# Cross-attention and a routed feed-forward layer: h kept in PSUM, token passes sized by chunk, empty blocks left out, loads reordered

**Trace summary.** One profiled execution on the slowest core, in us unless ns is written; L12 is line 12 of the kernel. 1 busy time (PEld: TensorE's weight loads), 2 busy tenths in 40 slices (PEclk: granted clock), 3 DMA queues, 4 the chain that ended last, 5 costly groups with the idle time before them and its releaser, 6 DMA issues.

```text
span 244.5 us, 4108 instructions
## 1 busy us (share of the span) xinstructions
PE 193.4 (79%) x1368; PEld 177.3 (73%) x1368; DVE 141.0 (58%) x369; ACT 117.0 (48%) x259; POOL 144.9 (59%) x151
## 2 busy tenths in 40 slices
PE   7699999977776749999779929796866998999500
PEld 4466998955765649999779829796856997999400
DVE  2667899856493294445393794368295539644200
ACT  2258776862401634267558614764842665415000
POOL 3003099691647994170997996398898389431220
PEclk9899999997596597999999997999995899999955
DMA  6998112847502108720065065019201200100010
GB/s 182 350 399 323 49 44 86 276 178 249 206 0 66 52 0 319 236 75 23 5 241 214 13 257 193 17 28 363 90 0 42 59 5 0 44 27 25 16 37 4
DMA packets 12094, 29.31 MB, mean 120 GB/s; under 512 B 2184, under 2 KB 8857, under 8 KB 11030
## 3 DMA queue, kind: packets, MB, share of 16 engines
q1 hardware_dynamic: 6320, 20.20, 22.9%
q0 software_dynamic: 2304, 4.86, 6.5%
q10 hardware_dynamic: 3430, 3.74, 4.7%
HBM read 24.59 MB, written 4.85 MB: 120 GB/s over the span
## 4 chain that ended last, share of the span: by engine, by line
PE 58%; DVE 13%; DMA 9%; issue 7%; POOL 5%; ACT 2%; SPq 1%; ACTq 1%; POOLq 0%; DVEq 0%
PE ps L977 28%; PE ps L1007 16%; DVE hT L1280 5%; DMA raw_gu<-in_Wgu 4%; PE ps L791 3%; DVE hT L1278 3%; DMA both<-in_ctxT 3%; POOL wgu L460 3%; PE ps L967 2%; DMA xin<-x_rows,table 2%; POOL wd L469 2%; PE ps L873 2%; DVE A L1270 1%; PE ps L832 1%; PE ps L852 1%
## 5 line engine op out<-in xcount | busy, mean ns | idle before, releaser
L977 PE MATMUL ps<-xhT,wgu 128*128 128x336 f32 (+1 forms) x528 | 82.5, 317 | 22.5 <-DVE A L1270 17.1
L977 PEld LDWEIGHTS ps<-xhT,wgu 128*128 128x128 f32 x528 | 78.7, 204 | 25.6 <-DVE A L1270 18.6
L460 POOL TENSOR_TENSOR wgu<-raw_gu,wgu 128x352 fp32r<-128x352 f32 (+1 forms) x28 | 52.9, 1925 | 23.1 <-ACT wgu L623 23.1
L1007 PE MATMUL ps<-wd,hT 128*128 128x256 f32 (+1 forms) x340 | 41.9, 282 | 0.0
L523 POOL DMA_INDIRECT out<-xin,table x24 | 24.1, 1002 | 28.9 <-DVE xin L1287 23.2
L1007 PEld LDWEIGHTS ps<-wd,hT 128*128 128x128 f32 (+1 forms) x340 | 40.4, 180 | 0.0
L1270 DVE TENSOR_TENSOR A<-V,ps 128x256 f32<-128x256 f32 (+1 forms) x40 | 18.4, 460 | 25.8 <-ACT V L707 11.6
L515 POOL DMA_INDIRECT xin<-x_rows,table x24 | 23.9, 995 | 10.1 <-issue 6.9
L717 ACT ACTIVATE hT<-A 128x256 fp32r<-128x256 f32 (+1 forms) x40 | 17.8, 446 | 23.5 <-DVE A L1270 22.8
L707 ACT ACTIVATE V<-ps 128x256 f32<-128x256 f32 (+1 forms) x40 | 16.7, 418 | 25.8 <-PE ps L977 21.0
L1278 DVE TENSOR_TENSOR hT<-A,hT 128x256 fp32r<-128x256 f32 (+1 forms) x40 | 28.0, 700 | 1.0
(11 more groups left out here) (139 smaller groups left out, 246.6 us busy)
## 6 DMA issues: line engine op xcount, KB each, us to landing
raw_gu<-in_Wgu SPq DMA_DIRECT2D x8, 1408.0 KB, 9.4
both<-in_Wd SPq DMA_DIRECT2D x8, 640.0 KB, 3.9
x_rows<-x ACTq DMA_DIRECT2D x8, 256.0 KB, 3.0
xin<-in_x SPq DMA_DIRECT2D x7, 256.0 KB, 10.2
both<-in_WdL SPq DMA_DIRECT2D x16, 64.0 KB, 4.3
both<-in_ctxT ACTq DMA_DIRECT2D x2, 480.0 KB, 8.7
xin<-x_rows,table POOLq DMA_INDIRECT x24, 3.0
out<-xin,table POOLq DMA_INDIRECT x24
```

The lines of the kernel that those rows point to most:

```text
L460: pool.tensor_tensor(lo[where], raw[where], hi[where].bitcast(F32), ALU.subtract)
L977: last = pe.matmul(ps[:, bank, 0:n], weights(j, w_part, c, i, kind), xhT[:, j % 2, x_part, c, 0:n], start=(c == 0 and (w_part, x_part) == ...
L1007: last = pe.matmul(y_of(k, size), hT[:, h_part, some], wd[:, j % SPLIT, i, w_part, :], start=(s == 0 and n == 0 and k % 2 == 0), stop=(s = ...
```

**Old kernel.**

| what | before |
|---|---|
| median of three runs | 248.45 us |
| the profiled execution's own time | 246.21 us |
| its span in the trace | 244.5 us |
| TensorE busy | 193.4 us, 79% of the span |
| VectorE busy | 141.0 us, 58% |
| ScalarE busy | 117.0 us, 48% |
| GpSimd busy | 144.9 us, 59% |

**Reference program.**

```
x = x + tanh(g_x) * cross_attention(layernorm(x), ctx)      # 8 x 256 tokens of 256, 120 context rows each
h = layernorm(x)
e = argmax(h @ router_w.T)                                  # one of 8 experts for each token
y = (silu(h @ gate_w[e].T) * (h @ up_w[e].T)) @ down_w[e].T # 704 inner columns
x = x + tanh(g_f) * y
```

**Modification.**

- h is written over the up product in PSUM; `hm` is gone. `high_h` and `low_h` read it there. The up products use three banks in turn, and wait for `low_h` of three chunks before; the gate products wait for silu alone.
- A pass takes 256, 272 or 336 tokens. TensorE branches at each of the six chunks of an expert, ScalarE in five places, VectorE in two; the counts are loaded one expert ahead.
- The third block (gather, normalization, transposes, copies, down products, scatter) stands in branches of its own, and is skipped where an expert has at most 256 tokens.
- The next expert's gate and up weights are loaded ahead of this one's down weights; ScalarE splits the two kinds at different places; GpSimd scatters expert j-1 ahead of the gather for j+2, where it scattered j behind it.
- Seven bf16 matmuls whose result nobody reads stand ahead of the first score weights.

```diff
-FEW = 2 * P
+SIZES = (2 * P, 2 * P + 16, G)
...
-        def either(eng, name, j, run):
...
+        def sized(eng, name, n_tokens, run):
...
+            with eng.If(n_tokens > SIZES[0]):
+                with eng.If(n_tokens > SIZES[1]):
+                    run(SIZES[2])
+                    eng.sem_inc(idle, 1)
+                with eng.Else():
+                    run(SIZES[1])
+                    eng.sem_inc(idle, 1)
             with eng.Else():
...
+                run(SIZES[0])
+                eng.sem_inc(idle, 1)
+
+        def third(eng, name, n_tokens, run, left_out=None):
...
+            with eng.If(n_tokens > SIZES[0]):
+                run()
+                eng.sem_inc(idle, 1)
+            with eng.Else():
+                if left_out is not None:
+                    left_out()
+                eng.sem_inc(idle, 1)
...
         def up_bank(q):
-            return 2 * (q % 2) + 1
+            return (1, 3, 7)[q % 3]
...
+            load_gu(1, Wgu[1])
             for e in range(1, E):
-                load_gu(e, Wgu[e])
+                if e + 1 < E:
+                    load_gu(e + 1, Wgu[e + 1])
                 load_d(e, Wd[e], WdL[e])
...
             for j in range(E):
+                if j:
+                    scatter(j - 1)
                 if j + AHEAD < E:
                     gather(j + AHEAD)
...
-                scatter(j)
+            scatter(E - 1)
...
                 if i < CI - 1:
-                    act.activation(hT[:, 2 * i, 0:n], hm[:, q % 3, 0:n], ACT.Copy).then_inc(a_hT, 1)
...
+                    act.activation(hT[:, 2 * i, 0:n], ps[:, up_bank(q), 0:n], ACT.Copy).then_inc(a_hT, 1)
...
             query_bias()
+            for _ in range(7):
+                pe.matmul(ps[:, 7, 0:2 * H], quiet[:, 0:P], quiet[:], start=True, stop=True)
             score_weights(0)
...
+            def up(j, s, n):
+                q = CI * j + s
+                i = chunk(q)
+                if q >= 2:
+                    pe.wait_ge(a_sg, q - 1)
+                if i < CI - 1:
+                    product(j, i, 0, gate_bank(q), n).then_inc(t_gu, 1)
+                    if q >= 3:
+                        pe.wait_ge(v_hT, q - 2)
+                    product(j, i, 1, up_bank(q), n).then_inc(t_gu, 1)
...
+                for s in range(CI):
+                    sized(pe, "pe", sizes[j], lambda n: up(j, s, n))
+                sizes.append(count(pe, j + 2))
+                if j + 1 < E:
+                    turn_x(j + 1, sizes[j + 1])
+                down(j, sizes[j])
...
+                up = ps[:, up_bank(q), 0:n]
                 if chunk(q) < CI - 1:
-                    dve.tensor_tensor(hm[:, q % 3, 0:n], sg[:, q % 2, 0:n], ps[:, up_bank(q), 0:n], ALU.mult).then_inc(v_h, 1)
+                    dve.tensor_tensor(up, sg[:, q % 2, 0:n], up, ALU.mult).then_inc(v_h, 1)
...
             def low_h(q, n):
                 i = chunk(q)
                 dve.wait_ge(a_hT, q + 1)
+                h = ps[:, up_bank(q), 0:n]
                 if i < CI - 1:
-                    dve.tensor_tensor(hT[:, 2 * i + 1, 0:n], hm[:, q % 3, 0:n], hT[:, 2 * i, 0:n].bitcast(F32), ALU.subtract).then_inc(v_hT, 1)
+                    dve.tensor_tensor(hT[:, 2 * i + 1, 0:n], h, hT[:, 2 * i, 0:n].bitcast(F32), ALU.subtract).then_inc(v_hT, 1)
```

More of the change, by code:

```diff
@@ L266, in flamingo_moe @@
         d_wq = [sem(f"d_wq{c}") for c in range(C)]
-        d_gu, d_d = [sem(f"d_gu{j}") for j in range(NP)], [sem(f"d_d{j}") for j in range(NP)]
+        d_gu, d_d = [sem(f"d_gu{j}") for j in range(E + RAW)], [sem(f"d_d{j}") for j in range(E + RAW)]
         a_hg, a_hd = sem("a_hg"), sem("a_hd")
@@ L508, in _, with fetch, send @@
             pool.wait_ge(v_tab, 1)
+            def fetch(j, k, signal):
+                pool.indirect_dma_start(
+                    out=seat(j, k), out_offset=None, in_=rows,
+                    in_offset=bass.IndirectOffsetOnAxis(ap=index(j, k), axis=0)).then_inc(signal, 16)
+            def send(j, k, signal):
+                if k < FULL:
+                    pool.wait_ge(v_out, FULL * j + k + 1)
+                else:
+                    pool.wait_ge(v_out3, j + 1)
+                pool.indirect_dma_start(
+                    out=out, out_offset=bass.IndirectOffsetOnAxis(ap=index(j, k), axis=0),
+                    in_=seat(j, k), in_offset=None, bounds_check=N - 1,
+                    oob_is_err=False).then_inc(signal, 16)
             def gather(j):
+                r = j % SEATS
                 if j >= SEATS:
[L513 to L517, removed]
-            def scatter(j):
[L521 to L526, removed]
+                    third(pool, "pool", sizes[j - SEATS], lambda: pool.wait_ge(d_scat[r], 16 * BL),
+                          lambda: pool.wait_ge(d_scat[r], 16 * FULL))
+                for k in range(FULL):
+                    fetch(j, k, d_gath[r][k])
+                third(pool, "pool", sizes[j], lambda: fetch(j, FULL, d_rest[r]))
+            def scatter(j):
+                for k in range(FULL):
+                    send(j, k, d_scat[j % SEATS])
+                third(pool, "pool", sizes[j], lambda: send(j, FULL, d_scat[j % SEATS]))
+            pool.wait_ge(v_used, 1)
+            sizes = [count(pool, 0)]
             for j in range(AHEAD):
                 gather(j)
+                sizes.append(count(pool, j + 1))
             low_gu(SPLIT - 1, 1)
@@ L546, in run @@
                     pool.wait_ge(v_where, 1)
-                gather(j)
+                    pool.wait_ge(a_sent, 1)
+                if j >= E + SEATS:
+                    pool.wait_ge(d_more_out, 16 * BL * (j - SEATS - E + 1))
+                for k in range(BL):
+                    fetch(j, k, d_more_in)
                 low_gu(j, 1)
                 low_d(j, 1)
-                scatter(j)
+                for k in range(BL):
+                    send(j, k, d_more_out)
             surplus(pool, "pool", run)
@@ L689, in gathered, with gathered3, turned_x3, copy @@
                 if j and k == 0:
-                    act.wait_ge(t_tx, 2 * j)
-                act.wait_ge(d_gath[j % SEATS][k], 16 * (j // SEATS + 1))
+                    act.wait_ge(t_tx, j)
+                if j and k == FULL:
+                    act.wait_ge(t_tx3, j)
+                if j >= E:
+                    act.wait_ge(d_more_in, 16 * BL * (j - E + 1))
+                elif k < FULL:
+                    act.wait_ge(d_gath[j % SEATS][k], 16 * (j // SEATS + 1))
+                elif j < SEATS:
+                    act.wait_ge(d_rest[j], 16)
+                else:
+                    third(act, "act", sizes[j - SEATS], lambda: act.wait_ge(d_rest[j % SEATS], 32),
+                          lambda: act.wait_ge(d_rest[j % SEATS], 16))
                 act.activation(xh[0:BLOCK[k], k, :], seat(j, k), ACT.Identity,
-                               scale=moment(j, k, 0), bias=moment(j, k, 1)).then_inc(a_xh, 1)
+                               scale=moment(j, k, 0), bias=moment(j, k, 1)).then_inc(a_xh if k < FULL else a_xh3, 1)
+            def gathered3(j, n_tokens):
+                third(act, "act", n_tokens, lambda: gathered(j, FULL), lambda: act.sem_inc(a_xh3, 1))
             def turned_x(j):
[L696 to L699, removed]
+                act.wait_ge(t_tx, j + 1)
+                act.activation(xhT[:, j % 2, 0, :, 0:FULL * P], TURNED, ACT.Copy).then_inc(a_xhT, 1)
+            def turned_x3(j, n_tokens):
+                def copy():
+                    act.wait_ge(t_tx3, j + 1)
+                    act.activation(xhT[:, j % 2, 0, :, REST], TURNED3, ACT.Copy).then_inc(a_xhT3, 1)
+                third(act, "act", n_tokens, copy, lambda: act.sem_inc(a_xhT3, 1))
             def silu(q, n):
@@ L726, in split, with split_d, chunks, run @@
                     high_gu(j, n, 4)
-                act.wait_ge(d_d[j], 48)
-                act.wait_ge(t_y, BL * (j - SPLIT + 1))
+            def split_d(j):
+                act.wait_ge(d_d[load_of(j)[0]], 48 * load_of(j)[1])
+                act.wait_ge(t_y, FULL * (j - SPLIT + 1))
+                act.wait_ge(t_y3, j - SPLIT + 1)
                 for n in range(2):
                     high_d(j, n, 2)
-            def experts(j):
-                def run(n, blocks):
-                    for s in range(CI):
+            def chunks(j, lo, hi, n_tokens):
+                def run(n):
+                    for s in range(lo, hi):
                         silu(CI * j + s, n)
@@ L738, in run, with sent, both_of @@
                             high_h(CI * j + s - 1, n)
[L739 to L743, removed]
+                sized(act, "act", n_tokens, run)
+            def sent(r):
+                def both_of(first):
+                    third(act, "act", sizes[r + SEATS], lambda: act.wait_ge(d_scat[r], 16 * (first + BL)),
+                          lambda: act.wait_ge(d_scat[r], 16 * (first + FULL)))
+                if r + SEATS < E:
```

(151 more changed lines are left out.)

89 lines of the change are left out of this document (51 added, 38 removed).

**After the run.** New time over old: 0.9266, so faster.

The kernel after takes 229.79 us (median of 10 runs, 227.98 to 231.56) beside 248.36 us for the kernel before on the same chip: a ratio of 0.9266, 95% interval 0.9225 to 0.9307. The kernel is 18.6 us faster. The profiled execution's span fell from 244.5 to 227.7 us. The experiments were timed in three groups, each beside the kernel before (medians 247.15, 247.3 and 245.58 us). Kernels of different groups are compared by their ratios to it; a difference of ratios is turned into time by 248.36 us. The kernel before scatters by up to 9 us within a group (243.66 to 253.0 us), and the ratios carry that scatter, so a difference that ratios and plain times tell differently is given both ways.

What follows compares the result with a forecast made beforehand. TensorE should bound the expert loop, but was held up by waits. The terms gave 248.45 - 15 - 1.7 - 3 - 3 + 6 = 231.75, or 232 us, with a range of 220 to 246 us.

Steps and rivals of the forecast that it cites:

- h in PSUM, 15 us: Expert loop: with h left in PSUM, low_h no longer stalls beside GpSimd's subtraction, saving 15 of TensorE's 17.1 us wait.
- Short passes and skipped blocks, 3 us: Expert loop: empty third blocks and passes of 272 instead of 336 columns save an estimated 3 us.
- Branches, 6 us: TensorE's 64 branches, where it had eight, cost about 0.1 us for each short jump, 6 us in all.
- The strongest way to slower: TensorE's 48 chunk branches each cost half of 1.45 us, 35 us in all, making the time 261 us.
- Seven matmuls, 1.7 us: First score products: the seven matmuls let them run like the second ones, 3.22 instead of 4.97 us, saving 1.7 us.
- Loads, 3 us: Gate and up weights' load, 9.42 us of the chain, starts ahead of another load it followed, saving an estimated 3 us.

**Why the prediction was right, and where its reason fell short.**

The forecast was 232 us, and the kernel took 229.79. The main cause: TensorE no longer stops behind a VectorE that is blocked while GpSimd subtracts. Its idle time ahead of the gate and up products that ended with the multiplication was 17.1 us before, and none of note after. Two parts of the change do this, and each by itself removes most of that wait: h in PSUM alone brought the kernel before from 247.15 to 237.32 us and the wait to 5.1, and the looser waits with a third bank for the up product, h still in SBUF, brought it from 245.58 to 234.7 us and the wait to 4.6. With neither, the change (with ScalarE's splits of the weights at their old place) waits 17.8 us for the multiplication again, and its ratio to the kernel before is only 0.98 (0.9733 to 0.9867), a gain of 5.0 us for all the rest. Added to that kernel in turn, the looser waits bring the ratio to 0.9357, 11.0 us, and h in PSUM to 0.916, 4.9 us more.

- **h in PSUM, 15 us.** The mechanism was read rightly: the subtraction of h's low part, with both operands in SBUF, stands still while GpSimd subtracts, and with one operand in PSUM it does not (0.42 us beside a running subtraction of GpSimd, where one had taken 7.19). The Trainium skill says this too ("SBUF — State Buffer", section "Who interferes with whom"): a VectorE instruction with two SBUF inputs contends with a GpSimd instruction that reads SBUF, and one with at most one SBUF input, outside the two-port modes, does not; the traces agree, with 8.86 us where h was put back in SBUF and 0.42 us with h in PSUM.
- **The step that fell short** is that the stall would go because of h alone, worth 15 us. By itself h was worth 9.8 us by the medians (its four executions spread over 10 us), and 4.9 beside the looser waits. The forecast gave nothing to these waits, which stood in the diff: the gate waits for silu alone, and three banks serve the up products. Put alone on the kernel before they gave 10.9 us, with the subtraction blocked for as long as ever (52.8 us in all), because TensorE runs further past a blocked subtraction: 60 products of the first expert instead of 42, in two kernels that differ in this wait alone. The two gains do not add up. Together they made 15.9 us with the late splits, so the forecast had the wait's price nearly right and its cause by half: that part is luck.
- **What h in PSUM is worth depends on where GpSimd works.** The change also lets ScalarE split the weights earlier. With h back in SBUF the whole came to 264.76 us, since GpSimd's run of subtractions then fell on an expert's last chunks and the down products idled 31.6 us for the blocked subtraction. With the splits back at their old place as well it came to 230.72 us. So the early split needs h in PSUM; and with h in PSUM the old place took 225.74 us (ratio 0.916, 0.9062 to 0.9257, against 0.9266, 0.9225 to 0.9307), so the early split gained nothing here and probably costs some 2.6 us.
- **A new wait, not foreseen.** ScalarE splits the down weights in the middle of an expert and stood 2.99 and 4.30 us ahead of that in two experts; in the second the weights had landed 1.31 us before it went on. Its silu comes late, and TensorE idles 5.8 us behind it, of 8.3 us in all that end with silu. Thus idle time ahead of the products fell by 9.7 us, not 15. With the splits at their old place 6.8 us still ended with a silu, so the wait moved more than it went.
- **Short passes and skipped blocks, 3 us: about right for the passes, open for the blocks.** With 336 columns for 272 TensorE was busy 6.2 us longer in these products, but part of it filled waits: the time rose by 1.8 us (229.79 to 231.57), by the ratios by 3.7 (0.9417 against 0.9266; the intervals overlap). The skipped blocks were not tried by themselves.
- **Branches, 6 us: not on TensorE.** The 66 products of an expert run through six branches in 8.27 us without a gap, and the 1.45 us without work that a change of expert had left (1.40 us at another) did not recur at any of the seven. The strongest way to slower, 35 us of branch gaps, did not come. Whether the branches cost elsewhere is open; the longer end, below, is where it may be.
- **Seven matmuls, 1.7 us: the size was right, the reason is not shown.** The first score products took 3.49 us instead of 4.97, a gain of 1.5 us, at a granted clock of 1.00 instead of 0.79. But with h in PSUM alone, without these matmuls, the same products took 3.49 us at 1.00; with the looser waits alone, without them too, 5.18 us at 0.79. The profiled executions of all eight kernels that have them show 1.00. So they may make the higher clock sure, but they are not needed for it.
- **Loads, 3 us: not shown.** With the old order the time was 1.0 us longer (229.79 to 230.75), by the ratios some 3.6 (0.9412 against 0.9266; the intervals overlap), and the loop took 129.5 us in place of 129.7.

So the total came out well in part because errors offset one another: the looser waits, priced at nothing, made up for what h was short of, the branches cost TensorE nothing that shows, and the new wait and the longer end were left out.

The end: from TensorE's last matmul to the end of the span it takes 4.2 us longer than before. In the two kernels made from the one before (h in PSUM alone, looser waits alone) it is 15.5 and 15.7 us, and in the seven made from the change 18.5 to 19.3, with h in SBUF, with the tight wait, with the old loads, with the old splits and without passes of 272 columns alike. So none of these makes it; the branches, with the third block's own code, and the order of the scatters are left. The rows of the instruction queue q8, from shortly ahead of the last matmul's end to the end of the span, first before (228.5 to 244.5 us) and then after (208 to 227.7 us):

```profile
q8 instruction: 5, 0.08, 2.1%
...
q8 instruction: 6, 0.10, 2.0%
```

Six loads of instructions, 16 KB each, stand where there were five, while the engines show nothing but VectorE's last additions and GpSimd's last two scatters. That points to the code of the added branches; it was not tried.

**What to carry to other kernels.**

When one engine blocks another for microseconds, look for both remedies: keep the operand off the contended path, and give the engine behind enough buffers and narrow enough waits to run past the stall. Their gains overlap (9.8 and 10.9 us alone, 15.9 together), so neither is priced by the total idle time. And before work of an off-path engine is started earlier, ask what it will collide with: the same early split cost little with h in PSUM (some 2.6 us by the ratios) and 34 us with h in SBUF (264.76 against 230.72).

**What the runs showed of the hardware that was not expected.**

- A blocked VectorE instruction can stand through several GpSimd instructions that follow one another closely: with h put back in SBUF, one of 8.86 us stood through the rest of two subtractions of 6.31 us together and then through those of 0.45 and 3.41 us, and ended 0.3 us after the last. It does not always: with the splits at their old place as well, one that began at 114.05 ended at 116.9 us, 0.3 us after the long subtraction that it had met (110.18 to 116.62) and during the next one; the next `low_h` was blocked again, for 3.68 us. What decides between the two is not shown.
- Where VectorE got in between, GpSimd's short subtraction took 0.65 us instead of 0.45. Its long ones were not slowed: a 128x1408 subtraction took 3224 ns on average in the kernel before and 3212 after.
- A branch ahead of each chunk left no gap on TensorE while its products ran: 66 products of 272 columns, with six branches among them, took 8.27 us in one stretch, and 66 of 336 columns in the kernel before, without these branches, 10.13 us; both are 30 ns for each column of a pass, the 66 together. The one stop inside an expert for which the profile names no releaser, 1.86 us, ended 0.06 us after the end of a `low_h` (152.99 us, 0.42 us long) whose bank the next product needed.
- A stop of TensorE is paid for again behind it: after 7.33 us without work its down products ran at a granted clock of 0.69, part of the time at the lower level (1.2 GHz), and in the kernel with five stops of 5.8 to 7.3 us they took 324 ns on average instead of 282.
